# Result steps spread over projections and contractions, and results written into dying operand channels

### What does this kernel compute?

```python
# layer 0
z_norm = _layer_norm(z, ln_w, ln_b)
a = (z_norm @ W_ap + b_ap) * sigmoid(z_norm @ W_ag + b_ag) * m
b = (z_norm @ W_bp + b_bp) * sigmoid(z_norm @ W_bg + b_bg) * m
out = einsum('bikc,bkjc->bijc', a, b)
x = z + (out @ W_z + b_z)
# layer 1
x_n = _layernorm(x, ln1_w, ln1_b)
left = sigmoid(x_n @ left1) * (x_n @ left2)
right = sigmoid(x_n @ right1) * (x_n @ right2)
p = einsum('nsre,nkre->nske', left, right)
p = _layernorm(p, ln2_w, ln2_b)
g = sigmoid(einsum('nsrz,zy->nsry', x_n, gate))
q = einsum('nrse,ez->nsrz', p, out_w) * g
out = x + q
```

### Which lines change?

The 16 steps of quadrant 4 come every second tick, in the projection and in contraction 5. Those of quadrant 5 come two in every three ticks, in the second projection and in the first seven ticks of contraction 6. Two quadrants are then alive beside the operands: each group of results of contractions 5, 6 and 7 is written, by group, into the slots of the operand channels that the same group has just read (`quad`, `rhs` half 0, `lhs` half 0). The second projection begins with the other half of its chunks, so that quadrant 4 in `lhs` half 0 is overwritten later. Of the restored rows, half 1 still comes back group by group behind contraction 6; half 0 now goes to `quad`, all eight groups at once, as soon as step 31 has been centred.

```diff
--- before.py
+++ after.py
@@ -67,6 +67,8 @@
     else:
         layer, op, kind, half = 1, ("rhs", "lhs")[k // CHUNKS - 6], "row", 0
         i = k % CHUNKS
+        if op == "lhs":
+            i = (i + GROUPS) % CHUNKS
     return layer, op, kind, half, i % GROUPS, i // GROUPS
 
 
@@ -114,6 +116,7 @@
     "x every other tick": dict(X_LAGS, stats=4, root=4, centre=5, norm=5, low=6,
                                turn_x=7, xt=7, store=8),
     "p with chunks": P_LAGS,
+    "p beside": P_LAGS,
     "p in contraction": dict(P_LAGS, gate_out=2, spread=0, gate_load=-3),
     "p alone": dict(P_LAGS, centre=1, norm=2, turn=2, turn_out=3, mix=3, spread=0, gate=2, gate_out=3, scale=4,
                     load=3, residual=4, store=5),
@@ -128,9 +131,13 @@
     def tick(phase, m=None, halves=(), unit=None, spill=None):
         ticks.append((phase, m, tuple(halves), unit, spill))
 
-    def contraction(q, steps={}, spills={}):
+    def contraction(q, steps={}, spills={}, phase="z in contraction"):
         for u in range(UNITS):
-            tick("z in contraction", steps.get(u), unit=(q, u), spill=spills.get(u))
+            tick(phase, steps.get(u), unit=(q, u), spill=spills.get(u))
+
+    def projection(k, steps):
+        for n in range(STEPS):
+            tick("p beside", steps.get(n), [2 * k + 2 * n, 2 * k + 2 * n + 1])
 
     for m in range(3 * STEPS):
         tick("z", m, [m])
@@ -153,12 +160,12 @@
         tick("x every other tick", X_BASE + 3 * STEPS + n // 2 if n % 2 == 0 else None,
              [128 + 2 * n, 129 + 2 * n], spill=(1, 0, (n - 20) // 3) if n in (20, 23, 26, 29) else None)
     contraction(4, {}, {2 * n: (1, 1, n) for n in range(4)})
-    for n in range(STEPS):
-        tick("p with chunks", P_BASE + n, [192 + 2 * n, 193 + 2 * n])
-    contraction(5)
-    for n in range(STEPS):
-        tick("p with chunks", P_BASE + STEPS + n, [224 + 2 * n, 225 + 2 * n])
-    contraction(6)
+    first = {2 * n: P_BASE + n for n in range(STEPS)}
+    second = {3 * n // 2: P_BASE + STEPS + n for n in range(STEPS)}
+    projection(6 * CHUNKS, first)
+    contraction(5, {n - STEPS: m for n, m in first.items()}, phase="p beside")
+    projection(7 * CHUNKS, second)
+    contraction(6, {n - STEPS: m for n, m in second.items()}, phase="p beside")
     for n in range(STEPS):
         tick("p in contraction", P_BASE + 2 * STEPS + n, unit=(7, n))
     tick("end")
@@ -367,19 +374,29 @@
 
 
         lhs_0 = operand["lhs"][:, 0].rearrange("p c j -> p (c j)")
+        rhs_0 = operand["rhs"][:, 0].rearrange("p c j -> p (c j)")
         quad_0 = quad[:, :, :].rearrange("p j c -> p (j c)")
 
         def quadrant(q):
 
             if q == 3:
                 return lhs_0.rearrange("p (c b n) -> p c b n", c=C, b=2)
-            if q == 7:
-                return quad_0.rearrange("p (g j c) -> p j g c", g=GROUPS_C, c=CG)
+            if q > 4:
+                return {5: quad_0, 6: rhs_0, 7: lhs_0}[q].rearrange("p (g j c) -> p j g c", g=GROUPS_C, c=CG)
             return (quad_0 if q < 4 else lhs_0).rearrange("p (j c) -> p j c", c=C)
 
-        def operand_of(layer, op, kh):
-            if layer == 1 and op == "lhs" and kh == 0:
-                return quad_0.rearrange("p (c j) -> p c j", j=P)
+        quad_operand = quad_0.rearrange("p (c j) -> p c j", j=P)
+
+        def made_operand(layer, op, half, kh):
+
+            if (layer, op, half, kh) == (1, "lhs", 1, 0):
+                return quad_operand
+            return operand[op][:, kh]
+
+        def read_operand(q, op, kh):
+
+            if kh == 0 and (op == "lhs" and q in (4, 5) or op == "rhs" and q == 7):
+                return quad_operand
             return operand[op][:, kh]
 
         chunk = sb("chunk", [P, CHUNK_RING, P * GRP], BF16)
@@ -475,6 +492,9 @@
                 return centred_v, START
             return centred_p if centre_on_pool(m) else centred_v, START + CENTRED[m]
 
+        def quadrant_of(m):
+            return m // STEPS - 4
+
         def newton_of(pair):
 
 
@@ -701,8 +721,17 @@
 
                 sp.wait_ge(contracted, after(GROUPS_C * q + group))
                 cs = slice(CG * group, CG * (group + 1))
-                sp.dma_start(operand["lhs" if layer == 0 else "rhs"][:, :, cs, :],
-                             spill_dram[layer][:, :, cs, :]).then_inc(restored[group], 16)
+                if layer == 0:
+                    sp.dma_start(operand["lhs"][:, :, cs, :], spill_dram[0][:, :, cs, :]).then_inc(restored[group], 16)
+                else:
+                    sp.dma_start(operand["rhs"][:, 1, cs, :], spill_dram[1][:, 1, cs, :]).then_inc(restored[group], 16)
+
+            def restore_first_rows():
+
+                sp.wait_ge(*centred_by(P_BASE + 2 * STEPS - 1))
+                for group in range(GROUPS_C):
+                    cs = slice(CG * group, CG * (group + 1))
+                    sp.dma_start(quad_operand[:, cs, :], spill_dram[1][:, 0, cs, :]).then_inc(restored[group], 16)
 
             for m in range(RING):
                 load_x(m)
@@ -736,6 +765,8 @@
                 unit = unit_at(t)
                 if unit and unit[0] in (2, 6) and unit[1] % 2:
                     restore(0 if unit[0] == 2 else 1, unit[1] // 2)
+                if t == TICK_OF[("centre", "step", P_BASE + 2 * STEPS - 1)] + 1:
+                    restore_first_rows()
             for n in range(RING):
                 sp.wait_ge(x_stored[n], 16 * (1 + 8 * STEPS // RING))
 
@@ -985,17 +1016,13 @@
                 if q == 4 and n == 0:
 
                     act.wait_ge(turned, after(4 * STEPS - 1))
-                if q in (5, 6) and n == 0:
-
-                    act.wait_ge(*centred_by(P_BASE + (q - 4) * STEPS - 1))
-                    act.wait_ge(*centred_by(P_BASE + (q - 4) * STEPS - 2))
                 act.wait_ge(contracted, after(e))
                 src = banks[n % 2][:, :, :].rearrange("p b (c j) -> p (b c) j", j=P)
                 if q == 3:
                     dst = quadrant(3)[:, n * CG:(n + 1) * CG]
                     src = src.rearrange("p c (n b) -> p c b n", b=2)
                 else:
-                    dst = quadrant(7)[:, :, n] if q == 7 else quadrant(q)[:, :, n * CG:(n + 1) * CG]
+                    dst = quadrant(q)[:, :, n] if q > 4 else quadrant(q)[:, :, n * CG:(n + 1) * CG]
                     src = src.rearrange("p c j -> p j c")
                 a.activation(dst, src, ACT.Copy).then_inc(quad_done, 1)
 
@@ -1076,6 +1103,9 @@
                     dve.wait_ge(spilled[1][0], 16 * 4)
                 if h // 2 == 6 * CHUNKS + GROUPS:
                     dve.wait_ge(spilled[1][1], 16 * 4)
+                if h // 2 == 7 * CHUNKS + GROUPS:
+
+                    dve.wait_ge(*centred_by(P_BASE + STEPS - 1))
                 dve.wait_ge(gated, after(h))
                 if h // 2 == 4 * CHUNKS:
 
@@ -1084,11 +1114,11 @@
                     v0 = GRP * group + h % 4 * (COLS // 2)
                     for o, name in enumerate(("lhs", "rhs")):
                         ps = banks[s][:, :, :].rearrange("p b (t o c) -> p o c (b t)", o=2, c=2 * C)
-                        last = v.tensor_tensor(operand_of(1, name, other)[:, :, v0:v0 + COLS // 2],
+                        last = v.tensor_tensor(made_operand(1, name, half, other)[:, :, v0:v0 + COLS // 2],
                                                ps[:, o, C:2 * C, :], sig_both(s)[:, o], ALU.mult)
                     last.then_inc(made, 1)
                     return
-                dst = operand_of(layer, op, other)[:, :, GRP * group + COLS * s:GRP * group + COLS * (s + 1)]
+                dst = made_operand(layer, op, half, other)[:, :, GRP * group + COLS * s:GRP * group + COLS * (s + 1)]
                 ps = banks[s][:, :, :].rearrange("p b (t c) -> p c (b t)", c=2 * C)
                 v.tensor_tensor(dst, ps[:, C:2 * C, :], sig[:, s], ALU.mult).then_inc(made, 1)
 
@@ -1133,8 +1163,8 @@
                 for c in range(0, COLS, 2):
                     if c:
                         root_in_gap()
-                    if m >= LAST_BASE:
-                        src = quadrant(7)[:, c0 + c:c0 + c + 2].rearrange("p a g c -> p g c a")
+                    if m >= P_BASE + STEPS:
+                        src = quadrant(quadrant_of(m))[:, c0 + c:c0 + c + 2].rearrange("p a g c -> p g c a")
                     elif kind == "p":
                         src = quadrant(4)[:, c0 + c:c0 + c + 2].rearrange("p a c -> p c a")
                     else:
@@ -1216,6 +1246,12 @@
                 else:
                     dve.wait_ge(x_turned, after(P_BASE - 1))
                 dve.wait_ge(stats_done, after(m))
+                if m >= P_BASE + STEPS:
+                    v.tensor_tensor(xc[:, h].rearrange("p t (g c) -> p t g c", c=CG),
+                                    quadrant(quadrant_of(m))[:, c0:c0 + COLS],
+                                    stats[:, m % 4, :, 1:2].unsqueeze(3).broadcast_to([P, COLS, GROUPS_C, CG]),
```

(6 more changed lines are left out.)

### What does the profiler show before the change?

One profiled execution on the slowest core, in us unless ns is written; L12 is line 12 of the kernel. 1 busy time (PEld: TensorE's weight loads), 2 busy tenths in 40 slices (PEclk: granted clock), 3 DMA queues, 4 the chain that ended last, 5 costly groups with the idle time before them and its releaser, 6 DMA issues.

```text
span 919.8 us, 25161 instructions
## 1 busy us (share of the span) xinstructions
PE 793.0 (86%) x9246; PEld 760.1 (83%) x9246; DVE 675.5 (73%) x1967; ACT 594.6 (65%) x816; POOL 597.2 (65%) x581
## 2 busy tenths in 40 slices
PE   3765667798989999799999998999899999999785
PEld 2654656798988998799988887988899989999775
DVE  5999998984998499845677876068834896067695
ACT  3998897476774477435777665377635775367675
POOL 6989996442885088706996665247742776189786
PEclk9999999999999999999999999999999999999999
DMA  4446665889994399678777797669852995966775
GB/s 129 114 120 201 199 202 177 286 301 379 301 325 134 98 277 319 204 233 310 219 211 236 210 297 285 252 179 281 277 183 84 277 299 160 344 215 218 228 258 192
DMA packets 154448, 211.89 MB, mean 230 GB/s; under 512 B 10712, under 2 KB 92888, under 8 KB 152280
## 3 DMA queue, kind: packets, MB, share of 16 engines
q1 hardware_dynamic: 153764, 210.21, 71.4%
q10 hardware_dynamic: 564, 0.08, 0.1%
HBM read 126.37 MB, written 83.89 MB: 229 GB/s over the span
## 4 chain that ended last, share of the span: by engine, by line
PE 38%; DVE 16%; DMA 14%; issue 13%; POOL 8%; ACT 6%; SPq 4%; DVEq 0%; POOLq 0%; ACTq 0%
PE bank L1409 20%; DVE stats L1142 6%; DMA xin<-in_x_dram 5%; PE ps_w L1458 4%; DMA xin<-x 4%; PE ps_t L1432 3%; PE bank L1388 3%; PE bank L1389 2%; POOL rstd L808 2%; POOL xin L840 2%; DMA xt<-xt 2%; POOL words L827 2%; DMA chunk<-xt 2%; DVE rhs L1093 1%; ACT xt L951 1%
## 5 line engine op out<-in xcount | busy, mean ns | idle before, releaser
L1409 PE MATMUL bank<-rhs,lhs 128*128 128x128 f32 x1536 | 226.9, 281 | 13.2 <-issue 4.8
L1409 PEld LDWEIGHTS bank<-rhs,lhs 128*128 128x128 f32 x1536 | 199.9, 196 | 14.8 <-issue 6.3
L808 POOL TENSOR_TENSOR rstd<-var,minus_half 128x8 f32<-128x8 f32 x112 | 198.6, 1773 | 8.8
L806 POOL TENSOR_TENSOR var<-stats,c_eps 128x8 f32<-128x8 f32 x112 | 29.4, 263 | 186.9 <-DVE stats L1142 186.9
L827 POOL TENSOR_TENSOR words<-xin,stats 128x504 f32<-128x504 f32 x128 | 134.3, 1050 | 10.9 <-PE ps_x L1469 6.2
L834 POOL TENSOR_TENSOR words<-words 128x504 bf16<-128x504 f32 x96 | 105.7, 1101 | 53.9 <-DVE words L1228 53.0
L915 ACT ACTIVATE sig<-bank 128x512 f32<-128x512 f32 x192 | 112.8, 609 | 29.7 <-PE bank L1389 28.4
L1142 DVE BATCH_NORM_STATS2 stats<-xin 128x6 f32<-128x128 f32 x512 | 123.1, 286 | 7.7 <-DMA xin<-in_x_dram 7.5
L951 ACT ACTIVATE xt<-ps_x 128x1024 bf16<-128x1024 bf16 x96 | 98.5, 1026 | 44.1 <-PE ps_x L1469 37.2
L840 POOL TENSOR_TENSOR xin<-xin,words 128x512 f32<-128x512 f32 x64 | 88.6, 1384 | 44.5 <-DMA xin<-x 38.7
L1469 PE MATMUL ps_x<-ident_b,words 128*128 128x128 bf16 x1024 | 80.9, 223 | 33.7 <-POOL words L834 31.3
(11 more groups left out here) (161 smaller groups left out, 2114.8 us busy)
## 6 DMA issues: line engine op xcount, KB each, us to landing
chunk<-xt SPq DMA_DIRECT2D x80, 512.0 KB, 4.7
xin<-in_x_dram SPq DMA_DIRECT2D x128, 256.0 KB, 3.8
xt<-xt SPq DMA_DIRECT2D x64, 512.0 KB, 5.5
x<-xin SPq DMA_DIRECT2D x64, 256.0 KB, 4.3
xin<-x SPq DMA_DIRECT2D x64, 256.0 KB, 4.9
out_dram<-xin SPq DMA_DIRECT2D x64, 256.0 KB, 4.5
spill<-lhs SPq DMA_DIRECT2D x8, 1024.0 KB, 5.9
chunk<-xcol SPq DMA_DIRECT2D x16, 512.0 KB, 5.6
```

Source lines behind the costliest of these rows:

```text
L808: g.tensor_tensor(rstd[:, m % 2], var[:, m % 2], minus_half[:, :], ALU.pow).then_inc(rooted, 1)
L1409: last = mm(bank[:, n], operand_of(q // 4, "lhs", kh)[:, c, :], operand["rhs"][:, kh, c, :], start=kh == 0, stop=kh == HALVES - 1)
```

### How fast was the old version?

| | before |
|---|---|
| time, median of 3 runs | 915.91 us |
| span of the profiled execution | 919.8 us |
| TensorE busy | 793.0 us (86%) |
| VectorE busy | 675.5 us (73%) |
| ScalarE busy | 594.6 us (65%) |
| GpSimd busy | 597.2 us (65%) |
| DMA traffic | 211.89 MB, mean 230 GB/s |

### What was predicted before the run?

The prediction took TensorE to set the pace, idling 9.9 us in the two projections for vector work and loads. From 915.9 us it took 8 us won back and added 0.5 us for the burst: about 908 us, range 902 to 915.

### What happened to the run time?

New time over old: 1.0339, so slower.

The changed kernel took 948.07 us (median of 4 runs, 946.23 to 950.13) beside 917.69 us for the kernel before in the same rounds. The ratio is 1.0339, 95% interval 1.0288 to 1.0390: slower by about 30 us.

What follows compares the result with a forecast made beforehand.

Steps and rivals of the forecast that it cites:

- TensorE sets the pace and idles 9.9 us in the two projections for vector work and loads.: Both contractions run TensorE without a gap (29.00 of 29 us); in the two projections it idles 9.9 us, awaiting vector work and loads.
- A projection tick then has about half the step work, and TensorE need not wait for it.: Two projections: moving eight of the first sixteen steps and five of the second into the contractions spares TensorE its waiting.
- 7 to 9 of the 9.9 us back.: Two projections: 7 to 9 us of TensorE's 9.9 us idle time won back, 1 to 3 us left at stage borders.
- The burst costs between 1 us less and 3 us more.: Restored rows fetched in one burst midway in the second contraction: between 1 us less and 3 us more than before.
- The way to end slower.: Burst delays chunk and residual loads, ScalarE holds evictions back, last contraction waits for rows: 12 us lost, about 920 us.
- New places for the results.: Result slots in the changed kernel: the forecast's sum has no term for them.

### Why was the prediction wrong?

The forecast was 908 us (902 to 915); the changed kernel took 948.07 us beside 917.69 us, slower by 3.4%. The main cause is that the loads of the steps kept their lead in ticks while the change made the ticks shorter. It accounts for nearly all of the 18.9 us by which the two pairs of projection and contraction grew; another 9.3 us were lost in contraction 7, mostly to a burst of eight loads. The gate chunk is a load of 512 KB that ScalarE spreads for each pair of steps. In the first projection it was issued 3.3 us before ScalarE wanted it, where it had been 6.3 us at the like pair before, and it took 5.0 to 7.2 us. ScalarE waits in order, the projection's gates stand behind it, and TensorE stands with them, 3.9 us in the stall looked at, followed by a stretch at half clock. With the gate chunk asked for one tick earlier, the residual's load two ticks earlier and the restored rows of the burst loaded one group every second tick, and nothing else changed, the kernel took 917.13 us beside 916.22 us.

- **"TensorE sets the pace and idles 9.9 us in the two projections for vector work and loads."** The numbers were right, and the two contractions without steps did run without a gap. The reading stopped short of saying which load, by how much it was in time. The trace before had it: ScalarE came to the spread of a gate chunk 6.3 us after the issue and still waited 0.31 us. There was no slack to give away.
- **"A projection tick then has about half the step work, and TensorE need not wait for it."** This is the step that failed. That the tick gets shorter was right; what hangs on a tick's length was not asked. The first projection with half of its steps took as long as with all of them: the first group of contraction 5 was evicted 74 us after the last of contraction 4, in the kernel before 76. Half the step work had moved into contraction 5, which ran without gaps and grew from about 24 to 38 us between its first and last evictions, and nothing was won ahead of it: TensorE now stood for the late gate chunks, 3.9 and 4.2 us at the longest. With all but the first of the gate chunks left out, the same distance in the projection was 59 us, and with all loads kept but asked for earlier it was 59 us as well.
- **"7 to 9 of the 9.9 us back."** Too large even with the loads in time. Then the first projection and contraction took 97.0 us against 100.0 before, and 98.9 for the kernel with the new places of the results alone and the steps in their old ticks; the second pair took 99.2 us in all three, and contraction 7 took 62.2 us against 59.5 and 57.1. So the spread won at most 2 to 3 us, in the first pair, about as much as two traces of the same work differed by (2.3 us), and the whole kernel was no faster for it (917.13 us, and 915.79 us with the places alone). What holds the second pair and contraction 7 was not settled.
- **"The burst costs between 1 us less and 3 us more."** The burst is the eight loads of restored rows that now leave at once, and the sum took 0.5 us for it. This term was mis-sized: TensorE's gap before contraction 7 went from 2.2 to 11.3 us, and the stretch grew by 9.3 us. The estimate went by the transfer rate. The delay came by a longer way: the load of a residual (the input that GpSimd adds to a step's result) took 11.8 us behind the burst, the add waited for it, the queue's engine stood at the store of that add, and the gate chunk was only issued after it. With the eight loads paced and nothing else changed, the gap was 4.3 us and the kernel took 939.16 us.
- **The way to end slower.** The forecast said that the burst would hold ScalarE and the evictions back, for 12 us, and gave a time slower by over 1% a chance of 0.10. ScalarE was held back in that way before contraction 7, but the larger part, 18.9 us in the two pairs of projection and contraction, needs no burst: with the rows paced the pairs still took 109.6 and 107.5 us, against 100.0 and 99.2 before.
- **New places for the results.** The forecast gave them no cost, rightly: alone they took 915.79 us, ratio 0.9971 (0.9944 to 0.9997).

How the loss divides is known only roughly. By the medians, the gate chunk one tick earlier was worth 14.6 us alone, the paced rows 8.9 us alone, and both together with the residual's load two ticks earlier 30.9 us. GpSimd waits for the residual in order, with the root of a younger step behind it. The residual's load was never moved alone. With the gate chunk already earlier, moving it took the first projection and contraction from 104.9 to 97.0 us. But with fifteen gate chunks left out and the residual's load untouched, that stretch took 97.2 us. So the gate chunks are what the first pair lost to, and the residual costs time there only beside them. In the second pair the gate chunk alone brought 106.2 to 104.8 us, the paced rows alone nothing (107.5 us), and all three 99.2 us.

The stall is not a matter of spread steps: in the kernel of 915.79 us, with the steps in their old ticks, asking for the gate chunk one tick later (2.0 us before ScalarE wanted it in the pair looked at) brought 970.12 us.

The clock took a share. Over the first projection and contraction its mean was 1.00 before, 0.94 after, and 1.00 once the loads were in time; eight matmul records took 1.81 us behind a stall and 0.95 ahead of it. TensorE's busy time therefore rose from 93.8 to 97.8 us in that stretch for the same work. The Trainium skill, "TensorE: Matmul & The Clock Gate", Part 1, says that the default state is throttled and that activity releases the throttle. The trace agrees here: the low stretch begins behind a stand of 3.93 us.

### What carries over to other kernels?

Where loads are placed by a count of iterations or ticks, the lead in time shrinks with the tick, and here by more than in proportion: from 6.3 to 3.3 us while the tick went from 4.5 to 3.4 us. Before making a tick shorter, read from the trace how many microseconds lie between issue and first use, and what stands behind the wait in the order of the engine that waits. A load that is just in time hardly shows in the list of waits (0.31 us here), and is the first to break. When an engine is held for several microseconds and the row names an idle releaser, follow the releaser's own row: here it led from VectorE to ScalarE to one DMA.

### What did the runs show of the hardware that was not expected?

With the steps in their old ticks, one tick of lead, about 4.5 us, on sixteen loads of 512 KB was worth 54.3 us (915.79 to 970.12 us), more than the waits alone: over the first projection and contraction with the late load the clock was 0.88, and TensorE was busy 104.6 of 130 us where the kernel before needed 93.8 us for the same work. Eight loads of 512 KB issued within 5.7 us raised a 256 KB load behind them from a median of 4.6 us to 11.8 us.
